# A two-block token kernel: the residual rows of the first block enter its output banks through an fp32 identity matmul, and the second norm reads them there

## Chip, cores and metric

The kernel runs on one core of one Trainium2 chip. The metric is the device time of one execution in microseconds (us). The engines are called as the profile calls them: PE (TensorE), ACT (ScalarE), DVE (VectorE), POOL (GpSimd) and SP (SyncE). PSUM is the memory that the PE writes its results to (here eight banks of 128 partitions x 512 fp32 columns); SBUF is the working memory.

## What is computed

1024 tokens with 256 channels go through two residual blocks. In the first, each token uses one of four experts, picked by its token id; in the second, eight routed experts (top 2) and a shared one work on the result of the first.

```
x = x + _L0_xattn_ref(_layernorm(x, axis=-1), itok_BxS_13_99985, ctx_2048, ctx_2048, ctx_2048)
x = x + _L0_ffn_ref(_layernorm(x, axis=-1), L0_ffn_gate_w, ...)
# first block, for each expert e of 4:
g = jax.nn.silu(einsum('bsd,fd->bsf', h, W[e]));  u = einsum('bsd,fd->bsf', h, W[e])
y = einsum('bsf,df->bsd', g * u, W[e]);  out = where(expert_ids == e, y, out)
```

The change concerns only the sum x + y that closes the first block, and the layer norm that opens the second.

## The kernel before

The tokens are sorted by expert and cut into eight tiles of 128 rows. DVE counts them (`sort_tokens`, L751 to L783), the PE adds the counts up (L1177 to L1179) and turns them into an order (L1183), and POOL gathers the rows of `x` in that order, one indirect DMA for each tile, into `xs` (L499). `xs` holds the residual rows from here to the end.

**First block.** For each tile DVE takes mean and variance (`statistics`, L816), ACT subtracts the mean (`center`, L554, into `xn`), the PE transposes the tile (`turn("x", t)`, L1198), and ACT and DVE split it in two parts of lower precision (`halve_x`, L571 and L854), since every product is done as three passes of such parts. `SEQ` has eleven pairs of a tile and an expert: the eight tiles, with three more for tiles in which two experts meet, at slots 5 to 7. For each pair q the PE multiplies up (`up1`), ACT and DVE form silu(g)·u (L590, L869), the PE transposes it (`turn("h", q)`) and multiplies down (`down1`). The results add up in `yall`, four PSUM banks; tile t has half t % 2 of bank t // 2. Because tiles and pairs add at different times, the four banks are first set to zero by matmuls with a block of zeros:

```python
pe.wait_ge(zeroed, 1)
pe.wait_ge(consts, 2)
for b in range(4):
    nc.tensor.matmul(yall[:, b], ones[:], zeros, start=True, stop=True)   # L1246
sort_tokens()
```

The PE program takes its work in a fixed order, written out in the loop at L1256 to L1268: the transposes of tiles 0 and 1 with short runs of idle matmuls behind them (`warm`, L1173), then in each round q `up1(q)`, the transposes of the tiles in `X_AT[q]`, `turn("h", q-1)` and `down1(q-2)`. The tiles 2 and 3 are turned in round 0, 4 to 7 in rounds 1 to 4.

**Second norm.** `statistics2(t)` on DVE works on a pair of tiles, one bank: it adds the bank to `xs` (L837), waits for itself, takes the statistics of both tiles from `xs` (L840 to L843) and writes the variance (L844). POOL raises it to the power -1/2 (L484), DVE forms the shift (`shifts`, L848), and ACT writes the normalized rows `xn` (`normalize`, L559, reading `xs`). Tiles 0 to 3 go in the last rounds of the first block; tiles 4 to 7 after the first transpose step of the second block. The semaphore `added1`, raised by L837, tells the PE that the banks may be overwritten by the second block's output (`down`, L1143).

**Second block.** `STEPS` is its order: a transpose step "t" of four tiles (L1285) for each half, the shared expert's units "us" (up, silu L661, product L1055, down), the router "r", "p", "q" between them, then 23 tiles of routed experts, then the last units and the sum. `work` is the silu and the product of a unit. Steps use two sets of PSUM banks in turn: step i may start once step i-2 is drained, so the second transpose step (step 3) waits for the product of the first unit (step 1). On ACT, the four `normalize` of tiles 4 to 7 stand ahead of the silu of that first unit (L653 ahead of L661).

Of the kernel before, what the change touches and what calls it, by code (L numbers as in the profile page):

```python
# [27 lines left out]
ALU = mybir.AluOpType  # L28
ACT = mybir.ActivationFunctionType
# [9 lines left out]
D = 256  # L39
# [128 lines left out]
def program(nc, x, ids, ctx_t, ws, wx, gate, out):  # L168
    with ExitStack() as ctx:
# [157 lines left out]
        zeroed = sem("zeroed")  # L327
# [216 lines left out]
        def _(act):  # L544
# [11 lines left out]
            def normalize(t):  # L556

                act.wait_ge(ln_ok, t + 1)
                nc.scalar.activation(xn[:, t], xs[:, t], ACT.Identity, bias=shift[:, t:t + 1],  # L559
                                     scale=rstd[:, t:t + 1]).then_inc(xn_ok, 1)  # L560

            def split_hi(n):
# [38 lines left out]
            for q in range(NP + 1):  # L601
# [18 lines left out]
                if q == NP:  # L620
                    normalize(2)
                    normalize(3)
            act.wait_ge(g_in, 16)
            nc.scalar.copy(g_hi, g_raw[:]).then_inc(ghi_ok, 1)
# [15 lines left out]
            def step(i):  # L640
# [7 lines left out]
                if kind == "t":  # L648
# [3 lines left out]
                    if h == 0:  # L652
                        for t in range(TH, NT):  # L653
                            normalize(t)
                elif kind == "us":
                    if u >= 2:
# [80 lines left out]
        def _(dve):  # L737
# [96 lines left out]
            def statistics2(t):  # L834

                b = t // 2
                nc.vector.tensor_tensor(xs[:, t:t + 2], yall[:, b].rearrange("p (t d) -> p t d", t=2),  # L837
                                        xs[:, t:t + 2], ALU.add).then_inc(added1, 1)
                dve.wait_ge(added1, b + 1)
                nc.vector.bn_stats(st[:, t], xs[:, t])  # L840
                link(nc.vector.bn_stats(st[:, t + 1], xs[:, t + 1]))
                nc.vector.bn_aggr(mv[:, t], st[:, t])
# [291 lines left out]
        def _(pe):  # L1134
# [40 lines left out]
            def sort_tokens():  # L1175
# [8 lines left out]
                last.then_inc(tok_mm, 1)  # L1184

            def turn(what, i):

# [54 lines left out]

            pe.wait_ge(zeroed, 1)
            pe.wait_ge(consts, 2)
            for b in range(4):
                nc.tensor.matmul(yall[:, b], ones[:], zeros, start=True, stop=True)  # L1246
            sort_tokens()
# [7 lines left out]
            at_y = [nc.tensor.snap(r, min_val=0, max_val=(NT - 1) * D) for r in regs1[NT:]]  # L1255
            for t in range(X_FIRST):  # L1256
                turn("x", t)
                warm(WAIT_TILE)
            pe.wait_ge(clo_ok, E1)
            for q in range(NP + 2):  # L1260
                if q < NP:
                    up1(q)
                for t in X_AT.get(q, ()):
                    turn("x", t)
                if 1 <= q <= NP:
# [183 lines left out]
```

## Time and profile before

| | |
|---|---|
| median of 3 timed runs | 190.67 us (189.6, 190.67, 190.75) |
| the profiled execution | 189.63 us, of which the span of the profile is 187.9 us |
| busy share | PE 78%, DVE 63%, ACT 48%, POOL 38% |
| mean granted PE clock | 0.891 of full speed |

The span runs from the first to the last instruction of the trace; 1.73 us of the execution lie around it. Times in a row of the trace are in us from the span's start. A busy PE is not a PE at its peak: a row of matmuls carries the tail of the last one, so that the distance between the starts of two rows is what a matmul costs in a row of them.

### The profile page before, as it was taken

The page shows a single profiled execution, that of the slowest core. Times are in us where ns is not written, and L with a number is a line of the kernel's source. Part 1 is how long each engine was busy: PE and PEld are TensorE (multiplying, and loading weights), DVE is VectorE, ACT ScalarE, POOL GpSimd, SP SyncE. Part 2 cuts the span into 40 slices and gives each one's busy share as a digit, 9 for nine tenths or more (in the row PEclk, how much of TensorE's full clock was granted, in tenths as well). Part 3 has the DMA queues.
Part 4 walks back from the last instruction along what each step waited for, and adds up shares of the span by engine and source line. Part 5 has one row for each costly group of instructions (what it writes and reads, how often), then busy time and mean ns, then how long its engine had stood idle before and what let it go on. Part 6 is the DMA issues. An engine that isn't in the chain of part 4 may idle for free.

```text
span 187.9 us, 3378 instructions
## 1 busy us (share of the span) xinstructions
PE 146.1 (78%) x1012; PEld 131.3 (70%) x1012; DVE 119.2 (63%) x361; ACT 90.3 (48%) x211; POOL 71.2 (38%) x94
## 2 busy tenths in 40 slices
PE   4966489797268889999559969999999999994000
PEld 2964378796166679889357769999999998883000
DVE  3975456686917588678897588656654654168900
ACT  3605354656152668329810354656554755179400
POOL 4175510400110200000006757787777766405460
PEclk9999756999955999999975999999999999999555
DMA  4546100016300099542221323323343320094120
GB/s 118 192 86 229 53 28 0 3 57 196 133 0 3 0 285 311 162 133 64 92 109 54 91 84 91 108 87 99 91 100 83 112 105 7 2 312 187 59 95 17
DMA packets 8018, 18.97 MB, mean 101 GB/s; under 512 B 1887, under 2 KB 2912, under 8 KB 8002
## 3 DMA queue, kind: packets, MB, share of 16 engines
q1 hardware_dynamic: 5026, 11.55, 19.2%
q0 software_dynamic: 2976, 7.22, 13.2%
q8 instruction: 9, 0.15, 0.3%
q14 instruction: 7, 0.06, 0.1%
HBM read 14.56 MB, written 5.11 MB: 105 GB/s over the span
## 4 chain that ended last, share of the span: by engine, by line
PE 55%; DVE 19%; ACT 10%; issue 6%; DMA 4%; POOL 2%; POOLq 1%; ACTq 0%; DVEq 0%
PE tp L1136 19%; PE yall L1136 15%; PE z L1136 9%; PE yall L1361 3%; PE z L1164 3%; DMA xs<-x_in_dram,tok 2%; ACT yall L732 2%; DMA stage<-ws_dram 2%; POOL out_dram L539 2%; DVE work L1055 2%; DVE xt_lo L854 1%; DVE ws_lo L812 1%; DVE st L816 1%; ACT xn L554 1%; DVE xr L949 1%
## 5 line engine op out<-in xcount | busy, mean ns | idle before, releaser
L1136 PE MATMUL yall<-w_hi,h_hi 128*128 (+1 forms) x68 | 22.1, 332 | 5.4 <-ACT h_hi L577 5.4
L529 POOL DMA_INDIRECT rows_out<-yp,row x23 | 22.9, 997 | 8.7 <-issue 5.2
L492 POOL DMA_INDIRECT xr<-rows_in,src x9 | 9.2, 1026 | 38.5 <-DVE src L1046 36.1
L484 POOL TENSOR_TENSOR rstd<-ve,half_neg 128x2 f32<-128x2 f32 x8 | 5.6, 706 | 37.7 <-DVE ve L844 25.7
L1136 PE MATMUL yall<-w_lo,h_hi 128*128 (+1 forms) x68 | 19.1, 287 | 0.0
L1095 DVE TENSOR_TENSOR hp<-sp_,tp 128x176 f32<-128x176 f32 x23 | 7.8, 337 | 17.0 <-ACT sp_ L693 16.9
L661 ACT ACTIVATE work<-z 128x512 f32<-128x512 f32 (+1 forms) x12 | 7.1, 594 | 22.2 <-PE tp L1136 21.9
L1136 PEld LDWEIGHTS yall<-w_hi,h_hi 128*128 128x128 f32 x68 | 13.4, 197 | 5.7 <-ACT h_hi L577 5.6
L492 POOL DMA_INDIRECT stage<-rows_in,src x14 | 13.7, 977 | 5.6 <-issue 3.7
L1055 DVE TENSOR_TENSOR work<-work,tp 128x512 f32<-128x512 f32 x10 | 6.9, 687 | 13.9 <-ACT work L661 8.6
L1136 PE MATMUL tp<-w_hi,h_hi 128*128 x46 | 15.3, 333 | 0.0
L1136 PE MATMUL tp<-w_lo,h_hi 128*128 x46 | 14.8, 323 | 0.0
L1136 PEld LDWEIGHTS yall<-w_lo,h_hi 128*128 128x128 f32 x68 | 13.5, 198 | 0.0
L706 ACT COPY yp<-yall 128x256 f32<-128x256 f32 x23 | 8.6, 372 | 9.7 <-DMA rows_out<-yp,row 6.4
L693 ACT ACTIVATE sp_<-tp 128x176 f32<-128x176 f32 x23 | 7.3, 319 | 12.1 <-PE tp L1136 12.1
L1136 PE MATMUL yall<-ws_hi,h_hi 128*128 128x256 f32 (+1 forms) x48 | 13.1, 304 | 0.0
L539 POOL DMA_INDIRECT out_dram<-xs,tok x8 | 7.8, 971 | 12.5 <-DVE xs L1126 8.7
L1136 PE MATMUL yall<-ws_lo,h_hi 128*128 128x256 f32 (+1 forms) x48 | 12.5, 290 | 0.0
L1136 PE MATMUL z<-xt_hi,ws_hi 128*128 128x512 f32 x24 | 11.0, 459 | 0.8 <-ACT xt_hi L651 0.8
L1136 PE MATMUL yall<-w_hi,h_lo 128*128 (+1 forms) x45 | 11.5, 296 | 0.0
L812 DVE TENSOR_TENSOR w_lo<-stage,w_hi 128x1216 fp32r<-128x1216 f32 x8 | 11.4, 1420 | 0.1
L499 POOL DMA_INDIRECT xs<-x_in_dram,tok x8 | 8.4, 1049 | 7.2 <-DVE tok L783 5.3
(219 smaller groups left out, 455.1 us busy)
## 6 DMA issues: line engine op xcount, KB each, us to landing
stage<-wx_dram SPq DMA_DIRECT2D x8, 608.0 KB, 3.9
stage<-ws_dram SPq DMA_DIRECT2D x6, 384.0 KB, 3.5
stage<-rows_out SPq DMA_DIRECT2D x3, 512.0 KB, 4.6
stage<-ctx_t_dram SPq DMA_DIRECT2D x4, 256.0 KB, 4.2
rows_in<-xn SPq DMA_DIRECT2D x2, 512.0 KB
xr<-rows_out SPq DMA_DIRECT2D x1, 512.0 KB, 7.0
rows_out<-yp,row POOLq DMA_INDIRECT x23, 2.4
stage<-rows_in,src POOLq DMA_INDIRECT x14, 3.0
```

The lines of the kernel that those rows point to most:

```text
L492: nc.gpsimd.indirect_dma_start(out=row_buf(j), out_offset=None, in_=rows_in, in_offset=bass.IndirectOffsetOnAxis(ap=src[:, j:j + 1].bitcas ...
L499: nc.gpsimd.indirect_dma_start(out=xs[:, t], out_offset=None, in_=x, in_offset=bass.IndirectOffsetOnAxis(ap=tok[:, t:t + 1].bitcast(U32), ...
L529: nc.gpsimd.indirect_dma_start(out=rows_out, out_offset=bass.IndirectOffsetOnAxis(ap=row[:, j:j + 1].bitcast(U32), axis=0), in_=yp[:, j % ...
L539: nc.gpsimd.indirect_dma_start(out=out, out_offset=bass.IndirectOffsetOnAxis(ap=tok[:, t:t + 1].bitcast(U32), axis=0), in_=xs[:, t], in_of ...
L661: nc.scalar.activation(sg[rows(u), u % 2], s[0][0:n], ACT.Silu).then_inc(silu_ok, 1)
L693: nc.scalar.activation(sp_[:, j % 2], slot[j % 2][1][:, 0:F2], ACT.Silu).then_inc(sp_ok, 1)
L706: nc.scalar.copy(yp[:, j % YP], yb[j % 2][:, 0]).then_inc(yp_ok, 1)
L812: nc.vector.tensor_tensor(lo, raw, hi.bitcast(F32), ALU.subtract).then_inc(lo_ok, 1)
L1055: nc.vector.tensor_tensor(hf[rows(u), u % 2], sg[rows(u), u % 2], b[rows(u)], ALU.mult).then_inc(drained, 1)
L1095: nc.vector.tensor_tensor(hp[:, j % 2, 0:F2], sp_[:, j % 2], slot[j % 2][1][:, F2:2 * F2], ALU.mult).then_inc(hp_ok, 1)
L1136: return nc.tensor.matmul(ps, lhs, rhs, start=start, stop=stop, skip_group_check=True)
L1164: last = nc.tensor.transpose(slot[j % 2][0][:, k * P:k * P + P], row_buf(j)[:, k * P:k * P + P], ident[:])
```

## The change

The zeroing matmuls are gone. In their place `residual(t)` on the PE adds the gathered rows of tile t into its half of the bank, as a matmul of `xs[:, t]` (moving, 256 columns, fp32) with the fp32 identity. It stands ahead of `turn("x", t)` in each of the eight places. The first one of a bank has the start flag; all later matmuls add. So the bank holds x + y at the end of the first block, DVE's add is gone, the second norm's statistics and `normalize` read the bank, and ACT copies the bank into `xs` (`keep_rows`), which now raises `added1`.

```diff
             def normalize(t):
                 act.wait_ge(ln_ok, t + 1)
-                nc.scalar.activation(xn[:, t], xs[:, t], ACT.Identity, bias=shift[:, t:t + 1],
+                nc.scalar.activation(xn[:, t], yflat[:, t * D:(t + 1) * D], ACT.Identity, bias=shift[:, t:t + 1],
                                      scale=rstd[:, t:t + 1]).then_inc(xn_ok, 1)
+            def keep_rows(b):
+                nc.scalar.copy(xs[:, 2 * b:2 * b + 2], yall[:, b].rearrange("p (t d) -> p t d", t=2)).then_inc(added1, 1)
...
                 if q == NP:
                     normalize(2)
                     normalize(3)
+            keep_rows(0)
+            keep_rows(1)
             act.wait_ge(g_in, 16)
...
                     if h == 0:
                         for t in range(TH, NT):
                             normalize(t)
+                        keep_rows(2)
+                        keep_rows(3)
...
             def statistics2(t):
                 b = t // 2
-                nc.vector.tensor_tensor(xs[:, t:t + 2], yall[:, b].rearrange("p (t d) -> p t d", t=2),
-                                        xs[:, t:t + 2], ALU.add).then_inc(added1, 1)
-                dve.wait_ge(added1, b + 1)
-                nc.vector.bn_stats(st[:, t], xs[:, t])
-                link(nc.vector.bn_stats(st[:, t + 1], xs[:, t + 1]))
+                nc.vector.bn_stats(st[:, t], yall[:, b, 0:D])
+                link(nc.vector.bn_stats(st[:, t + 1], yall[:, b, D:2 * D]))
...
+            def residual(t):
+                pe.wait_ge(x_in[t], 16)
+                add(yflat[:, t * D:(t + 1) * D], ident[:], xs[:, t], start=t % 2 == 0)
...
-            pe.wait_ge(zeroed, 1)
             pe.wait_ge(consts, 2)
-            for b in range(4):
-                nc.tensor.matmul(yall[:, b], ones[:], zeros, start=True, stop=True)
             sort_tokens()
...
             for t in range(X_FIRST):
+                residual(t)
                 turn("x", t)
                 warm(WAIT_TILE)
...
                 for t in X_AT.get(q, ()):
+                    residual(t)
                     turn("x", t)
```

On the PE the order changes at the start and at each tile's transposes. Before, from the first instruction on (`tp` and `z` are PSUM banks, `counts` the counts by expert):

```order
L1246 MATMUL yall<-xr,ones 128x512 [waits consts,zeroed]
L1246 MATMUL yall<-xr,ones 128x512 x3
L1177 MATMUL tp<-counts,ones 128x4 [waits counted]
L1178 MATMUL tp<-counts,upper 128x4
L1179 MATMUL tp<-counts,ones 128x5
L1173 MATMUL z<-upper,ones 128x128 x30
```

Now, in the same place:

```order
L1182 MATMUL tp<-counts,ones 128x4 [waits counted,consts]
L1183 MATMUL tp<-counts,upper 128x4
L1184 MATMUL tp<-counts,ones 128x5
L1178 MATMUL z<-upper,ones 128x128 x30
L1188 MATMUL z<-xr 128x8 [waits hot1_ok]
```

The three count matmuls are now the first thing that the PE does. Further down, a round of the first block now reads so (here `up1(3)`'s last two matmuls, tile 6's rows, its transposes, then those of a pair):

```order
L1141 MATMUL z<-w_hi,xt_lo 128x256 [waits half_lo]
L1141 MATMUL z<-w_hi,xt_lo 128x256
L1141 MATMUL yall<-xs,ident 128x256 [waits x_in6]
L1208 MATMUL tp<-ident,xn 128x128 [waits half_lo,xn_ok]
L1208 MATMUL tp<-ident,xn 128x128
L1208 MATMUL tp<-ident,work 128x128 [waits half_lo,mul1_ok]
```

The third row is new, one in each tile's place; the others stood there before in the same order.

On ACT the end of the first block and the first transpose step of the second read so before:

```order
L559 ACTIVATE xn<-xs,shift,rstd 128x256 [waits ln_ok] x2
L624 CAST g_hl<-g_raw 128x2x10 [waits g_in]
L651 CAST xt_hi<-z0 128x512 [waits z_ok]
L651 CAST xt_hi<-tp0 128x512
L559 ACTIVATE xn<-xs,shift,rstd 128x256 [waits ln_ok] x4
L661 ACTIVATE work<-z1 128x512 [waits mul1_ok,z_ok]
```

And now:

```order
L559 ACTIVATE xn<-yall,shift,rstd 128x256 [waits ln_ok] x2
L564 COPY xs<-yall 128x512 x2
L630 CAST g_hl<-g_raw 128x2x10 [waits g_in]
L657 CAST xt_hi<-z0 128x512 [waits z_ok]
L657 CAST xt_hi<-tp0 128x512
L559 ACTIVATE xn<-yall,shift,rstd 128x256 [waits ln_ok] x4
L564 COPY xs<-yall 128x512 x2
L669 ACTIVATE work<-z1 128x512 [waits mul1_ok,z_ok]
```

Two copies stand behind tiles 0 to 3, ahead of the casts of the transpose step, and two behind tiles 4 to 7, ahead of the first unit's silu.

## Rows read from the trace of the kernel before

**Rows 1.** The chain of work that ended last, start of the span (start us, us, what)

```profile
2.37 1.86 PE yall L1246 x4
...
8.47 4.59 DMA xs<-x_in_dram,tok
```

**Rows 2.** Timeline, start: start us, us, engine, line, op, out<-in, count [idle before <-releaser]

```profile
2.88 0.23 DVE L763 TENSOR_REDUCE counts<-xr 128x9 bf16<-128x72 f32 x1
4.41 0.19 DVE L767 TENSOR_TENSOR xr<-tp,xr 128x32 f32<-128x32 f32 x1 [1.17 <-PE tp L1179]
...
4.15 3.25 PE L1173 MATMUL z<-upper,ones 128*128 128x128 bf16 x30
7.77 4.63 PE L1173 MATMUL z<-upper,ones 128*128 128x128 bf16 x80
14.58 0.44 PE L1198 MATMUL tp<-ident,xn 128*128 128x128 f32 x2 [2.18 <-ACT xn L554]
```

**Rows 3.** Timeline: the PE's transposes of tiles 2 to 7; ACT's cast of tile 6

```profile
17.59 0.44 PE L1198 MATMUL tp<-ident,xn 128*128 128x128 f32 x2 [0.41 <-ACT xn L554]
20.57 0.52 PE L1198 MATMUL tp<-ident,xn 128*128 128x128 f32 x2 [2.53 <-ACT xn L554]
23.35 0.69 PE L1198 MATMUL tp<-ident,xn 128*128 128x128 f32 x2 [0.98 <-ACT xn L554]
26.30 0.69 PE L1198 MATMUL tp<-ident,xn 128*128 128x128 f32 x2 [0.56 <-ACT xn L554]
30.12 0.63 PE L1198 MATMUL tp<-ident,xn 128*128 128x128 f32 x2
33.47 0.44 PE L1198 MATMUL tp<-ident,xn 128*128 128x128 f32 x2 [0.79 <-ACT xn L554]
...
31.12 0.37 ACT L571 CAST xt_hi<-tp 128x256 fp32r<-128x256 f32 x1
```

**Rows 4.** Timeline of the PE: the transpose step and a product's passes

```profile
54.92 1.06 PE L1285 MATMUL z<-ident,xn 128*128 128x128 f32 x4
55.77 1.06 PE L1285 MATMUL tp<-ident,xn 128*128 128x128 f32 x4
...
27.99 0.41 PE L1136 MATMUL yall<-w_hi,h_hi 128*128 x1
28.20 0.41 PE L1136 MATMUL yall<-w_lo,h_hi 128*128 x1
```

**Rows 5.** Timeline of DVE, ACT and PE: second norm of tiles 0 to 3

```profile
47.97 0.68 DVE L837 TENSOR_TENSOR xs<-yall,xs 128x512 f32<-128x512 f32 x1
48.68 0.43 DVE L840 BATCH_NORM_STATS2 st<-xs 128x6 f32<-128x256 f32 x1
51.87 0.16 DVE L848 SCALAR_TENSOR_TENSOR shift<-mv,rstd 128x2 f32<-128x2 f32 x1
...
53.32 1.10 ACT L559 ACTIVATE xn<-xs,shift,rstd 128x256 f32<-128x256 f32 x2
...
53.47 0.58 PE L1136 MATMUL yall<-w_hi,h_hi 128*128 x1 [5.42 <-ACT h_hi L577]
```

**Rows 6.** The same engines: second norm of tiles 4 to 7, to the next transposes

```profile
56.86 0.59 ACT L651 CAST xt_hi<-z 128x512 fp32r<-128x512 f32 x1 [2.35 <-PE tp L1285]
62.85 2.10 ACT L559 ACTIVATE xn<-xs,shift,rstd 128x256 f32<-128x256 f32 x4 [4.91 <-DVE shift L848]
64.86 0.57 ACT L661 ACTIVATE work<-z 128x512 f32<-128x512 f32 x1
...
66.62 0.66 PE L1285 MATMUL z<-ident,xn 128*128 128x128 f32 x4 [1.38 <-DVE work L1055]
```

**Rows 7.** Timeline: one operation read from PSUM and from SBUF

```profile
58.16 0.68 DVE L1002 TENSOR_TENSOR xt_lo<-tp,xt_hi 128x512 fp32r<-128x512 f32 x1
67.95 0.68 DVE L915 TENSOR_TENSOR h_lo<-work,h_hi 128x512 fp32r<-128x512 f32 x1
```

**Rows 8.** Windows: PE, PEld, DVE, ACT, POOL busy (count), granted clock, DMA share, GB/s

```profile
51.00:52.00 1.00, 0.00 (x0) 0.00 (x0) 0.86 (x6) 0.00 (x0) 0.00 (x0) 0.76 0.05 19
```

## Prediction

> **What bounds the kernel now.** I read the chain of work that ended last first, then the timelines of the places that the change touches, then windows for the granted clock. The chain starts with the four zeroing matmuls: the PE is in them from 2.37 to 4.23 us, and the gathers, with everything behind them, hang on the sort that follows [rows 1]. In the first block the chain hops between DVE, ACT and PE. Ahead of most tile transposes the PE stands idle for the centred rows [rows 3]. At 48 us the PE runs out of work and waits 5.42 us [rows 5]: DVE sums and takes statistics of tiles 0 to 3, POOL makes the power, ACT normalizes. The same happens with tiles 4 to 7: the PE has units to do meanwhile, but ACT has its four normalizations in front of the first unit's silu at 64.86, and the next transposes come only at 66.62, after 1.38 us of idle PE [rows 6]. From there to the end the chain is PE for the most part, so what is gained by 66.62 should be kept. The PE's share of busy time (78%) is not what decides here; these three pauses are.
>
> **Term 1, the start.** The counts are ready on DVE at 2.88 + 0.23 = 3.11, but DVE continues with them only at 4.41 [rows 2], since the PE must finish the zeroing at 4.23. Without it: 3.11, about 0.1 to reach the PE, about 0.25 for three tiny matmuls, 0.1 back: 3.56. Gain 0.85, with 0 and 1.12 (4.23 - 3.11) as ends. I take 0.85, because the gathers are issued at 8.47 directly behind this chain [rows 1], and the 30 idle matmuls at 4.15 [rows 2] move forward with it. The PE then wakes up 0.8 us later. The 30 idle matmuls cost 3.25 / 30 = 0.108 us each, the 80 behind them 4.63 / 80 = 0.058, so they are at the two clock levels, 1.2 and 2.4 GHz. If the rise stays some five us behind the first matmul, it comes about 0.8 us late against the program: some 15 of the 80 cost 0.05 more, 0.8 us in all, inside the 2.18 us for which the PE idles before tile 0 [rows 2]. Cost nothing.
>
> **Term 2, the eight identity matmuls.** No row shows an fp32 product of 256 columns. An fp32 transpose of 128 columns costs (55.77 - 54.92) / 4 = 0.21 us at the lower clock, just what a pass of 256 columns of the split products costs (28.20 - 27.99 = 0.21) [rows 4]. So fp32 data cost two passes. Ends: one pass (0.21 at 1.2 GHz, 0.11 at 2.4) and, if the fp32 stationary side doubles it once more, four (0.85 and 0.43). I take four, as both operands are fp32 and the row nearest in kind already doubles for one.
>
> (The Trainium skill, page "FP8 and Floating Point Precision", section "TensorE Precision Notes", says that a true fp32 product goes four times through the array; no row of this trace tests it. By it the price would be the upper end.)
>
> What is hidden: `x_in` has landed before each, since the centred rows that the transposes wait for are made from it. Tile 0 lies in the 2.18 us of idle. Tile 1 has no idle behind its `warm`, but what it pushes back by 0.2 to 0.4 us (`up1(0)`) is met by ACT, which is busy with centring and a cast at that time. Tiles 2 to 7 have 0.41, 2.53, 0.98, 0.56, 0 and 0.79 us of idle before them [rows 3], against 0.43, 0.43, 0.85, 0.85, 0.85 and 0.43 us of cost (tiles 4 to 6 at the lower clock: their two transposes read 0.63 to 0.69 us instead of 0.44). Excess on the PE: 0.02 + 0 + 0 + 0.29 + 0.85 + 0 = 1.16. Not all of it reaches the path. For tile 6 ACT's cast starts at 31.12, while the transposes end at 30.75 [rows 3]: 0.85 later is 31.60, so the cast slips by 0.48, and the idle time before tile 7 (0.79) takes part of that. I take 0.3 us lost, with 0 and 1.2 as ends.
>
> **Term 3, second norm, tiles 0 to 3.** DVE's add takes 48.68 - 47.97 = 0.71 us until the statistics start, its wait for itself included, and there are two before the first shift at 51.87 [rows 5]. So the shift, the normalizations, the PE's next product (53.47) and the transpose step move forward by 1.42. POOL's power of tiles 0 and 1 runs beside DVE's second pair, as before. The statistics now read PSUM. A subtraction of 512 columns reads 0.68 us with one operand in PSUM and 0.68 us with all of them in SBUF [rows 7], so I take no cost for the place; ends -0.1 and +0.25.
>
> (The Trainium skill speaks against the change here: in the page "VectorE: DVE Perf Modes", section "The TRN2 errata — SBUF-src ops pay a fixed extra latency per instruction", its table gives a VectorE operation from PSUM 120 cycles of fixed cost and one from SBUF 58, at 0.96 GHz. An estimate from it: 0.065 us for each of eight statistics, 0.5 us in all, and the whole gain would be 1.9 instead of 2.4. The pair of rows 7 does not show that difference, so the sum goes by the rows.)
>
> The two new copies of 512 columns on ACT stand between the normalizations and the casts of the transpose step. The cast of 512 columns from PSUM takes 0.59, about 0.5 start to start [rows 6]. The last normalization ends at 54.42 [rows 5], so at 53.0 now; copies to 54.0; the step's casts come at 56.86 - 1.42 = 55.44 [rows 6]. 1.4 us of slack: free, as long as the PE does that step at the lower clock.
>
> **Term 4, tiles 4 to 7.** Again two adds less on DVE: the first shift, and ACT's four normalizations behind it, begin another 1.42 earlier, 2.84 in all: 62.85 becomes 60.01 [rows 6]. They take 2.1 and end at 62.1. Then the two copies, about 1.0, and the silu starts at 63.1 instead of 64.86: 1.8 earlier, of which 1.42 are term 3. So this half gives only 0.4: the copies take 1.0 back, since they stand ahead of the silu. Its inputs are there: with term 3 the PE has the first unit ready at about 61. Behind the silu come the product on DVE and the transposes, 66.62 - 1.8 = 64.8. By then the PE is through the second unit, which used to end 1.38 before 66.62 and now ends 1.42 earlier, at 63.8: it still waits, for the same thing. The released banks (`added1`) are asked for later than the copies end.
>
> **Sum.** -0.85 + 0.3 - 1.42 - 0.4 = -2.4 us (-2.37 rounded). The profiled execution took 189.63, of which 187.9 are span; it becomes 187.3. That execution is 1.04 below the median of the runs shown (190.67), which lie at two levels, 189.6 and 190.7. A new median may land at either, 187.3 or 188.3; I give 187.8. About 1% is what a measurement of this kernel can tell from no change, 1.9 us.
>
> **Rivals.**
> *The clock stays up.* The PE's idle time at 48 us shrinks from 5.42 to about 4.0, and the granted clock fell within the window 51 to 52, mean 0.76 [rows 8], 3.5 us into it. If it now stays at 2.4 GHz, the six-matmul product and the transpose step need 1.7 us less; but then ACT's copies and the small cast (end at about 54.2) hold the casts, and 1.2 remain. Total -3.6: 186.0 to 187.1. For it: the drop came late in the pause. Against: 4.0 is still longer than 3.5.
> *Most is eaten.* The statistics cost more from PSUM (0.5) and the identity matmuls reach the path with 0.9 rather than 0.3: -2.4 + 0.5 + 0.6 = -1.3, so 188.3 to 189.4, about no change. For it: six of the eight matmuls stand in a block in which the three engines hand work to each other with little room. Against: rows 7, and the idle times of rows 3.
> *Slower.* One mechanism: each identity matmul costs twice what I take (weight loads between passes that nothing hides, 1.7 us at 1.2 GHz and 0.85 at 2.4). Excess over rows 3: 0.44 + 0 + 0.7 + 1.1 + 1.7 + 0.1 = 4.0, with some 0.5 for tile 1: 4.5. Against a gain of 0.85 + 1.42 + 0.4 = 2.7 this is +1.8: 191.4 to 192.5. It turns at about 1.3 us a matmul at the lower clock. Against: no row shows such an unhidden load.
> *It does not shorten the start.* If the first gather lands when it did, term 1 is void: -1.5, 188.1 to 189.2. Against: its 4.59 us follow its issue.
>
> **Chances.** Forecast 0.52 (own range 186.6 to 188.9); clock stays up 0.15; most eaten 0.18; start not shortened 0.08; slower 0.07. Predicted 187.8. The range reaches down over the clock case and up over the eaten one, 185.9 to 189.9. Faster by over 1% (below 188.8): most of the forecast, the clock case and a part of the start case: 0.68. Within 1%: 0.25. Slower by over 1%: 0.07.
>
> **What would show it.** The count matmuls at about 3.2 us and the first gather at 7.6; an identity matmul of 0.43 at full clock, from start to start; idle before tile 3 still over 1 us; the first shift of tiles 0 to 3 about 2.5 us behind DVE's last weight split instead of 3.90 (51.87 - 47.97); the copies on ACT at 0.5 each, and the silu behind them; the PE's second transpose step 2.4 us earlier. Wrong: a transpose of tile 5 to 7 more than a microsecond behind its centred rows, a statistic above 0.5 us, or a gap of the PE that is new behind 65 us.

## Result: 188.46 us against 190.71, and what the profile after shows

In 20 timed runs of each kernel the median is 188.46 us (186.19 to 190.29) for the changed kernel and 190.71 us (189.32 to 192.08) for the kernel before; the ratio is 0.984, 95% interval 0.980 to 0.988. This ratio leaves out as slow the seven of the changed kernel's twenty runs that took over 189 us, and none of the kernel before; over all runs the gain is 1.2%, in medians and in means, and that is the figure to keep. The forecast was 187.8 us in 185.9 to 189.9.

The profiled execution of the changed kernel (189.53 us, span 187.8, mean clock 0.907) is one of these seven, hardly faster than the profiled one of before (189.63, span 187.9). So a second profile of the same kernel stands beside it; its span is 185.0. Milestones, in us from the start of the span:

| milestone | before | after | after, second profile |
|---|---|---|---|
| first statistics on DVE | 13.09 | 12.57 | 11.45 |
| second norm begins (before: the add) | 47.97 | 47.38 | 46.48 |
| PE's second transpose step | 66.62 | 63.64 | 62.75 |
| routed experts begin | 109.64 | 107.61 | 106.62 |
| last expert product | 157.48 | 157.38 | 154.59 |
| span | 187.9 | 187.8 | 185.0 |

The distances between these rows are the result. Against before, the second profile has -1.64 at the start, +0.15 in the first block, -2.38 in the second norm, +0.85 from there to the experts, +0.13 in the experts, 0 behind them: -2.9. The first profile has -0.52, -0.07, -2.39, +0.95, +1.93, 0: -0.1. The second norm gave the same in both; what differs is the start and the experts, where no line was changed.

The start, from the timelines of PE, DVE and POOL of the first profile, as in [rows 1 and 2]:

```profile
3.30 0.16 PE L1182 MATMUL tp<-counts,ones 128*128 128x4 bf16 x1 [3.30 <-DVE counts L771]
...
3.63 0.19 DVE L775 TENSOR_TENSOR xr<-tp,xr 128x32 f32<-128x32 f32 x1 [0.35 <-PE tp L1184]
...
7.69 1.14 POOL L499 DMA_INDIRECT xs<-x_in_dram,tok  x1 [4.57 <-DVE tok L791]
...
12.57 0.43 DVE L824 BATCH_NORM_STATS2 st<-xs 128x6 f32<-128x256 f32 x1 [0.97 <-DMA xs<-x_in_dram,tok]
...
12.62 0.67 PE L1141 MATMUL yall<-xs,ident 128*128 128x256 f32 x2 [1.00 <-DMA xs<-x_in_dram,tok]
```

The counts are asked for at 3.30, the first gather is issued at 7.69 instead of 8.47, and 0.05 us behind the first statistics the PE reads the same tile with the identity matmul. (The profile writes one such matmul of 256 columns as x2.)

The identity matmul's price, and a transpose still waiting for its centred rows, from the PE's timeline:

```profile
16.70 0.59 PE L1141 MATMUL yall<-xs,ident 128*128 128x256 f32 x2
17.13 0.38 PE L1208 MATMUL tp<-ident,xn 128*128 128x128 f32 x2
...
20.03 0.44 PE L1208 MATMUL tp<-ident,xn 128*128 128x128 f32 x2 [2.09 <-ACT xn L554]
```

From start to start it is 17.13 - 16.70 = 0.43 us at 2.4 GHz, and the pause before tile 3 is still 2.09 us long (2.53 in [rows 3]).

Second norm, tiles 0 to 3, from the timelines of DVE, ACT and PE; the rows answer to [rows 5] and [rows 6]:

```profile
47.38 0.42 DVE L845 BATCH_NORM_STATS2 st<-yall 128x6 f32<-128x256 f32 x1
...
49.85 0.16 DVE L853 SCALAR_TENSOR_TENSOR shift<-mv,rstd 128x2 f32<-128x2 f32 x1
...
51.21 1.04 ACT L559 ACTIVATE xn<-yall,shift,rstd 128x256 f32<-128x256 f32 x2
52.12 1.09 ACT L564 COPY xs<-yall 128x512 f32<-128x512 f32 x2
...
51.38 0.58 PE L1141 MATMUL yall<-w_hi,h_hi 128*128 x1 [3.92 <-ACT h_hi L581]
...
54.77 0.58 ACT L657 CAST xt_hi<-z 128x512 fp32r<-128x512 f32 x1 [1.45 <-PE tp L1294]
```

From the start of the norm to the first shift it is 2.47 us instead of 3.90. The copies end at 53.2 and ACT still sits idle for 1.45 us ahead of the cast: they cost nothing here. The PE's pause is 3.92 us instead of 5.42.

Second norm, tiles 4 to 7, on ACT, DVE and PE:

```profile
59.33 2.02 ACT L559 ACTIVATE xn<-yall,shift,rstd 128x256 f32<-128x256 f32 x4 [3.48 <-DVE shift L853]
61.24 1.07 ACT L564 COPY xs<-yall 128x512 f32<-128x512 f32 x2
62.18 0.63 ACT L669 ACTIVATE work<-z 128x512 f32<-128x512 f32 x1
...
62.90 0.69 DVE L1060 TENSOR_TENSOR work<-work,tp 128x512 f32<-128x512 f32 x1 [1.65 <-issue]
...
62.97 0.61 PE L1141 MATMUL tp<-xt_lo,ws_hi 128*128 128x512 f32 x2
63.64 0.66 PE L1294 MATMUL z<-ident,xn 128*128 128x128 f32 x4
```

The silu starts 2.68 us earlier than before (64.86 in [rows 6]). The PE goes into the transposes at 63.64, straight from its second unit, which ends at 62.97 + 0.61 = 63.58. The pause of 1.38 us that stood in [rows 6] is gone. But the transposes still stand behind DVE's product, which ends at 62.90 + 0.69 = 63.59, 0.05 us ahead of them, as it did before (65.88 + 0.69 = 66.57, against 66.62). From DVE's and the PE's timelines before:

```profile
65.88 0.69 DVE L1055 TENSOR_TENSOR work<-work,tp 128x512 f32<-128x512 f32 x1 [1.10 <-PE tp L1136]
...
67.59 0.39 PE L1136 MATMUL yall<-ws_hi,h_hi 128*128 128x256 f32 x1
```

And after, from the waits between 63 and 65 us (engine, line and what it waited for: us in all, times, longest; PEld is the PE's weight load) and the PE's timeline:

```profile
PEld z L1294 <- DVE work L1060: 0.5, 1, 0.5
...
64.96 0.39 PE L1141 MATMUL yall<-ws_hi,h_hi 128*128 128x256 f32 x1 [0.22 <-ACT h_hi L644]
```

The last row is the first down product, at 64.96 instead of 67.59: it waits for ACT's cast of the hidden rows. Measured from the start of the norm it comes 17.58 us behind it instead of 19.62. So of the 2.39 us that were gained at the transposes 2.04 are left at the next product.

Where it was lost again, first by windows around the router (PE, PEld, DVE, ACT, POOL busy, then granted clock, DMA share, GB/s); before:

```profile
90.00:95.00 5.00, 1.74 (x8) 1.09 (x6) 4.73 (x5) 3.67 (x5) 0.00 (x0) 1.00 0.34 109
95.00:100.00 5.00, 4.17 (x30) 3.85 (x31) 4.77 (x11) 0.62 (x1) 0.39 (x1) 0.59 0.07 26
```

and after:

```profile
90.00:95.00 5.00, 1.95 (x22) 1.95 (x23) 4.87 (x7) 2.01 (x3) 0.00 (x0) 0.63 0.39 125
95.00:100.00 5.00, 5.00 (x16) 4.00 (x15) 4.39 (x13) 0.00 (x0) 2.56 (x3) 0.50 0.11 31
```

The PE is idle for most of 90 to 95 in both, but the granted clock is 1.00 there before and 0.63 after, and then 0.59 against 0.50. In windows of 1 us the clock is low for 6.8 us before, from 96 on, and for 10.2 us after, from 91 on.

Then in the experts, in the first profile but not in the second. The waits in the stretch 105 to 160 us (engine, line and what it waited for: us in all, times, longest), before:

```profile
ACT yp L706 <- DMA rows_out<-yp,row: 6.4, 5, 1.6
```

and after:

```profile
ACT yp L714 <- DMA rows_out<-yp,row: 6.7, 4, 3.1
```

And ACT's and the PE's timelines after, where the longest of these waits ends:

```profile
145.17 0.37 ACT L714 COPY yp<-yall 128x256 f32<-128x256 f32 x1 [3.06 <-DMA rows_out<-yp,row]
...
146.19 0.44 PE L1370 MATMUL yall<-ident,hp 128*128 128x128 f32 x2 [1.37 <-DVE hp L1100]
```

A result of an expert tile goes from PSUM into one of four buffers (`yp`) and from there out by an indirect DMA. ACT waited 3.06 us for a buffer, and the PE ran dry 1 us later.

### The profile page after: what moved, and what is told of

Read it like the earlier page. It is cut to its first block, busy times and chain, and to the rows that moved or that the text cites. A ratio compares the mean times of both kernels' runs of the same rounds, so it can differ in the third digit from the quotient of the medians.

```text
span 187.8 us, 3402 instructions
## 1 busy us (share of the span) xinstructions
PE 145.7 (78%) x1024; PEld 130.3 (69%) x1024; DVE 116.7 (62%) x357; ACT 92.1 (49%) x215; POOL 71.9 (38%) x94
## 4 chain that ended last, share of the span: by engine, by line
PE 34%; DVE 20%; ACT 13%; issue 12%; POOL 9%; DMA 8%; POOLq 1%; ACTq 0%; DVEq 0%
PE yall L1141 11%; PE tp L1141 10%; PE z L1141 7%; POOL stage L492 4%; POOL rows_out L529 4%; DMA xs<-x_in_dram,tok 3%; DMA rows_out<-yp,row 2%; ACT yall L740 2%; DMA stage<-ws_dram 2%; ACT work L669 2%; POOL out_dram L539 2%; DVE xt_lo L859 1%; DVE ws_lo L820 1%; DVE st L824 1%; ACT xn L554 1%
## 5 line engine op out<-in xcount | busy, mean ns | idle before, releaser
L492 POOL DMA_INDIRECT xr<-rows_in,src x9 | 10.0, 1110 | 39.2 <-DVE src L1051 36.8
L714 ACT COPY yp<-yall 128x256 f32<-128x256 f32 x23 | 8.6, 374 | 10.5 <-DMA rows_out<-yp,row 6.7
L1141 PE MATMUL tp<-w_hi,h_lo 128*128 x46 | 11.1, 322 | 0.0
```

Source lines behind the costliest of these rows:

```text
L492: nc.gpsimd.indirect_dma_start(out=row_buf(j), out_offset=None, in_=rows_in, in_offset=bass.IndirectOffsetOnAxis(ap=src[:, j:j + 1].bitcas ...
L714: nc.scalar.copy(yp[:, j % YP], yb[j % 2][:, 0]).then_inc(yp_ok, 1)
L1141: return nc.tensor.matmul(ps, lhs, rhs, start=start, stop=stop, skip_group_check=True)
```

## Experiments

Twelve experiments ran, with ten kernels; ratios are to the kernel before on the same chip, with 95% intervals. Each diff is against the kernel named.

**1. The changed kernel with the zeroing kept at the start.** It takes the shortened start away.

```diff
-                add(yflat[:, t * D:(t + 1) * D], ident[:], xs[:, t], start=t % 2 == 0)
+                add(yflat[:, t * D:(t + 1) * D], ident[:], xs[:, t])
...
+            pe.wait_ge(zeroed, 1)
             pe.wait_ge(consts, 2)
+            for b in range(4):
+                nc.tensor.matmul(yall[:, b], ones[:], zeros, start=True, stop=True)
             sort_tokens()
```

> The changed kernel with the four zeroing matmuls put back at the start of the PE's program, and the identity matmuls adding onto the zeroed banks. My theory (the start is worth what the first gather moves): 0.5 to 0.8 us slower than the changed kernel, so a ratio to the kernel before of about 0.987 to 0.989; in the trace the first gather back at about 8.5 us and the first statistics at about 13.1. Rival (the start is hidden because the first gather lands at its own time): no difference from the changed kernel, ratio about 0.984.

Measured: 0.989 (0.982 to 0.996), median 189.45. First statistics at 13.14, second norm 16.27 us long (to the transposes), as in the changed kernel. The median is 1.0 us above the changed kernel's, which would fit what the sum took for the start. But the intervals overlap, and experiment 4, whose start is the same, comes out 0.6 us below the changed kernel: the times do not price the start.

**2 and 3. The kernel before with the zeroing moved,** first behind the count matmuls, then behind the sort's last matmuls. The diff is that of the second:

```diff
                 last.then_inc(tok_mm, 1)
+                for b in range(4):
+                    nc.tensor.matmul(yall[:, b], ones[:], zeros, start=True, stop=True)
...
-            for b in range(4):
-                nc.tensor.matmul(yall[:, b], ones[:], zeros, start=True, stop=True)
             sort_tokens()
```

> The kernel before, with its zeroing matmuls moved behind the three count matmuls, nothing else of the change. My theory: 0.5 us faster than the kernel before (ratio 0.997), the first gather at 7.7 us, the first statistics at about 12.6, and the whole first block moved by that 0.5. Rival (the sort is not on the path): ratio 1.000. If the PE's later rise to the higher clock mattered, it would show as a slower first block than in the changed kernel.

> The kernel before with its zeroing matmuls behind the sort's last matmuls, in place of where they stood; nothing else of the change. In the first try they stood ahead of the 30 idle matmuls and pushed these, and with them the sort, back by 1.7 us; here nothing on the sort's path waits for them. My theory (the zeroing at the start is a term of its own): first gather at 7.7 us, first statistics at 12.6 or 11.5, 0.5 to 1.6 us faster than the kernel before, ratio 0.992 to 0.997. Rival: the zeroing costs nothing where it stood, ratio 1.000.

Measured: 0.998 (0.995 to 1.002) and 0.996 (0.993 to 1.000), medians 190.19 and 190.37. The first attempt missed its aim. The PE's timeline:

```profile
3.45 1.87 PE L1181 MATMUL yall<-xr,ones 128*128 128x512 bf16 x4
5.11 2.89 PE L1173 MATMUL z<-upper,ones 128*128 128x128 bf16 x30
7.83 0.35 PE L1185 MATMUL z<-xr 128*128 128x8 f16 x8
```

The zeroing now pushes the 30 idle matmuls back, and the sort's own matmuls stand behind these. The gather came at 8.68, not earlier than 8.47. In the second attempt it did come early, on POOL:

```profile
7.63 1.15 POOL L499 DMA_INDIRECT xs<-x_in_dram,tok  x1 [4.50 <-DVE tok L783]
```

and on the PE:

```profile
14.27 0.41 PE L1200 MATMUL tp<-ident,xn 128*128 128x128 f32 x2 [0.99 <-ACT xn L554]
```

The first statistics were at 11.44, 1.65 us earlier than before, but the first transposes only 0.31 us earlier (14.58 in [rows 2]): the PE is in its idle matmuls until 13.27 and spends 0.99 us more until it starts. The row names ACT's centred rows for these 0.99 us, but they were done at 12.87. And the second norm is reached at 48.02, as before (47.97). In this profile the early gather is worth nothing at the second norm: the PE's idle matmuls and, behind them, the block take it back.

**4. No identity matmuls,** zeroing kept as in experiment 1.

```diff
             for t in range(X_FIRST):
-                residual(t)
                 turn("x", t)
...
                 for t in X_AT.get(q, ()):
-                    residual(t)
                     turn("x", t)
```

> As the kernel with the zeroing put back, and without the eight identity matmuls; it leaves out the residual sum of the first block, so that the second block works on the first block's output alone. My theory: the identity matmuls lie in the PE's idle time, so this takes the same time as the kernel with the zeroing put back, within 0.3 us, or a little more, since the PE's clock falls again at 20 us in the first block as it did before the change. Rival (the identity matmuls cost path time, 0.3 to 1.2 us): faster than that kernel by that much.

Measured: 0.986 (0.981 to 0.991), median 187.88. That is 1.6 us below experiment 1, as the rival would have it, though the intervals of the ratios overlap. The profiles do not put it down to the matmuls: their spans differ by 1.4 us (186.1 against 187.5), and the experts alone by 1.6 (47.88 against 49.47, a matter of the buffers, see experiments 8 and 9). In the first block the kernel without them is not faster but slower: from the first statistics to the second norm 34.96 us against 34.69 with the matmuls, and from the first to the fourth product on DVE 13.07 against 12.57 (12.90 in the kernel before, 12.57 in the changed one). The windows show why; without the identity matmuls:

```profile
20.00:25.00 5.00, 3.92 (x17) 3.63 (x18) 2.42 (x9) 1.66 (x5) 2.29 (x3) 0.50 0.19 52
25.00:30.00 5.00, 4.32 (x21) 3.65 (x19) 2.56 (x12) 3.08 (x8) 0.71 (x1) 0.51 0.00 0
```

and with them (experiment 1):

```profile
20.00:25.00 5.00, 3.28 (x22) 2.58 (x22) 2.43 (x10) 2.12 (x5) 2.70 (x3) 1.00 0.19 52
25.00:30.00 5.00, 3.19 (x21) 2.30 (x20) 2.56 (x12) 3.08 (x8) 0.71 (x1) 1.00 0.00 0
```

The two kernels differ in these matmuls alone. With them in its pauses the PE keeps 2.4 GHz, and does more instructions in less busy time; without them it falls to 1.2 GHz, as it does in the kernel before (0.58 and 0.50 in the same windows). The other profiles bear it out, with one exception. Of the eight with the identity matmuls seven have the clock at 1.00 from 12 to 36 us and take 12.56 to 12.61 us from the first to the fourth product; in experiment 5 it is low for 3.4 us and they take 12.81. All six without them have 10 to 14 us of low clock there and take 12.82 to 13.08.

**5. The second norm undone:** DVE copies the bank into `xs`, all the rest reads `xs`, and ACT copies nothing. Start and identity matmuls stay.

```diff
-                nc.vector.bn_stats(st[:, t], yall[:, b, 0:D])
-                link(nc.vector.bn_stats(st[:, t + 1], yall[:, b, D:2 * D]))
+                nc.vector.tensor_copy(xs[:, t:t + 2], yall[:, b].rearrange("p (t d) -> p t d", t=2)).then_inc(added1, 1)
+                dve.wait_ge(added1, b + 1)
+                nc.vector.bn_stats(st[:, t], xs[:, t])
+                link(nc.vector.bn_stats(st[:, t + 1], xs[:, t + 1]))
```

> The changed kernel, but DVE copies each bank into the row buffer ahead of the statistics, which with the normalizations read that buffer as before; ScalarE's copies are gone. Undoes terms 3 and 4 and leaves the start and the identity matmuls. My theory: the DVE copy of 512 columns takes what the sum took (0.6 to 0.7 us, four times), so about 1.8 to 2.3 us slower than the changed kernel, ratio 0.994 to 0.997. Rival (the gain comes from the clock or the start, not from DVE's sums): ratio stays at about 0.984 to 0.988.

Measured: 1.000 (0.996 to 1.004), more lost than was expected. The whole gain is gone, though this kernel keeps the other parts: the start and the identity matmuls by themselves show no gain in the time. DVE's timeline:

```profile
47.93 0.68 DVE L841 COPY xs<-yall 128x512 f32<-128x512 f32 x1
48.65 0.43 DVE L843 BATCH_NORM_STATS2 st<-xs 128x6 f32<-128x256 f32 x1
...
51.84 0.16 DVE L851 SCALAR_TENSOR_TENSOR shift<-mv,rstd 128x2 f32<-128x2 f32 x1
```

and the PE's:

```profile
66.58 0.66 PE L1292 MATMUL z<-ident,xn 128*128 128x128 f32 x4 [1.36 <-DVE work L1058]
```

3.91 us to the shift and 1.36 us of idle PE ahead of the transposes: [rows 5] and [rows 6] once more, within 0.04 us. So the second norm's gain is the DVE pass, copy or add, that is gone from ahead of the statistics; who makes the sum does not matter. (Its profile has a long wait in the experts too, see below.)

**6. The changed kernel again,** for a second profile: 0.983 (0.977 to 0.989).

> The changed kernel itself, as the reference of this group: ratio about 0.984, with runs spread over some 4 us. In a profiled run without a late scatter the expert tiles keep the two us of lead that they start with.

Its first gather, issued at 7.64, landed 2.9 us later, at 10.5, instead of 4.85 us as in the first profile. Nobody takes it up at once: DVE is in its weight splits (L756) until 11.45, where the first statistics start, and the PE in its idle matmuls until 12.23. The PE's timeline then has:

```profile
13.22 0.67 PE L1141 MATMUL yall<-xs,ident 128*128 128x256 f32 x2 [0.99 <-issue]
```

**7. The copies of tiles 4 to 7 behind the silu.** The forecast blamed these for 1.0 us.

```diff
-                        keep_rows(2)
-                        keep_rows(3)
...
                     pending.append(u)
                     u += 1
+                    if u == 1:
+                        keep_rows(2)
+                        keep_rows(3)
```

> The changed kernel with ScalarE's two copies of tiles 4 to 7 behind the first unit's silu instead of ahead of it. The sum's own step 4 (the copies take back 1.0 us) says: silu, product and the PE's second transpose step 0.9 us earlier, ratio 0.979. Rival, read from the changed kernel's trace (the PE has only just finished the second unit when the transposes start, so it is the PE that decides there): transposes at the same time, within 0.2 us of the changed kernel.

Measured: 0.985 (0.981 to 0.989), the changed kernel's own. ACT's timeline:

```profile
60.00 0.60 ACT L667 ACTIVATE work<-z 128x512 f32<-128x512 f32 x1
60.48 1.08 ACT L564 COPY xs<-yall 128x512 f32<-128x512 f32 x2
...
63.01 0.65 ACT L644 CAST h_hi<-work 128x512 fp32r<-128x512 f32 x1
```

and the PE's:

```profile
61.92 0.60 PE L1295 MATMUL z<-ident,xn 128*128 128x128 f32 x4
...
63.72 0.39 PE L1142 MATMUL yall<-ws_hi,h_hi 128*128 128x256 f32 x1 [0.76 <-ACT h_hi L644]
```

The silu came 0.93 us earlier (13.87 us behind the start of the norm instead of 14.80) and the transposes 0.48 (15.79 instead of 16.27), between theory and rival. DVE's product now ends 0.55 us ahead of the transposes, so here it is the PE's second unit that decides. But the PE then waits 0.76 us for the cast `h_hi`, which stands behind the copies and the second unit's silu. Its first down product is 17.59 us behind the norm, the very distance of the second profile of the changed kernel (64.07 - 46.48).

**8 and 9. Eight result buffers instead of four for the expert tiles,** in the changed kernel, twice. The four more lie in the silu's buffer, which is free then; tiles 0 to 15 go round eight, the rest round four.

```diff
+        def y_at(j):
+            return j % (2 * YP) if j < 16 else j % YP
...
-                if j >= YP:
-                    act.wait_ge(back[j % YP], 16 * (j // YP))
-                nc.scalar.copy(yp[:, j % YP], yb[j % 2][:, 0]).then_inc(yp_ok, 1)
+                if y_uses(j):
+                    act.wait_ge(back[y_at(j)], 16 * y_uses(j))
+                nc.scalar.copy(y_buf(j), yb[j % 2][:, 0]).then_inc(yp_ok, 1)
```

> The changed kernel with eight instead of four buffers for the routed experts' results (the first sixteen tiles use them). Theory: POOL needs 2.6 us for a gather and a scatter and the PE 2.0 us for a tile, so POOL falls behind and ScalarE waits for a buffer, and a late scatter costs up to 3 us in some runs: with eight buffers ScalarE's waits for scatters nearly go, the fast runs stay the same or gain up to 0.5 us, the slow ones come down, the median falls by 0.5 to 1.5 us and the spread shrinks. Rival (the spread is the PE's clock or the DMA, not the ring): median and spread as for the changed kernel.

> The changed kernel with eight result buffers, again, beside the next one: ratio 0.9725, all expert tiles in 47.25 us as before, spread 1 us.

**10 and 11. The same in the kernel before,** twice.

> The kernel before with the same eight buffers. Theory of the ring: the kernel before has the same waits, so it gains about as much as the changed kernel does, ratio 0.993 to 0.998, and the change's own worth shows as about 2.5 us between the two kernels with eight buffers. Rival (only the changed kernel runs into the ring): ratio 1.000.

> The kernel before with eight result buffers, again. What is open is why the change looked like 4.4 us between the two kernels with eight buffers and 2.7 with four. Theory A: in the kernel before, the PE falls to the lower clock in the first block, sometimes early (two such spells in the profile of the last run, which took 1.1 us longer there), and the identity matmuls keep it up; then this run shows a spell in the first block again and a median near 190.3. Theory B: chance of the runs; then the median comes to about 188.5 to 189.5, as the difference in the profiles' second norm and start (2.4 and 0.5 to 1.6) would have it.

Measured, changed kernel: 0.973 (0.969 to 0.977) and 0.974 (0.970 to 0.978), medians 185.91 and 186.00, all twelve runs within 185.57 to 186.56. Kernel before: 0.995 (0.992 to 0.999) and 0.995 (0.992 to 0.999), medians 190.35 and 190.36, within 188.62 to 191.46. The wait for a buffer is no longer among the waits of the stretch; the first rows of that view, changed kernel with eight buffers:

```profile
DVE hp L1114 <- ACT sp_ L713: 16.3, 22, 0.9
ACT sp_ L713 <- PE tp L1155: 16.2, 23, 3.3
...
ACT yp L726 <- PE yall L1155: 2.7, 12, 0.6
```

The experts take 47.25 to 47.30 us in all five profiles with eight buffers, that of experiment 12 included, 47.84 to 48.13 in the five with four buffers and no long wait, and 49.47 to 49.77 in the four with one. What tells the last two apart is when one scatter lands, the tenth of 23:

| profiles | tenth scatter lands behind its issue | longest wait for a buffer | experts |
|---|---|---|---|
| four buffers: before, experiments 2, 3, 6 | 2.5 to 2.7 us | 1.3 to 1.7 us | 47.84 to 48.13 us |
| four buffers: experiment 4 | not in the trace | 1.5 us | 47.88 us |
| four buffers: first after, experiments 1, 5, 7 | 4.1 to 4.3 us | 2.8 to 3.1 us | 49.47 to 49.77 us |
| eight buffers: experiments 8, 9, 12 | 4.0 to 4.3 us | none | 47.25 to 47.26 us |
| eight buffers: experiments 10, 11 | 2.7 to 2.8 us | none | 47.25 to 47.30 us |

In the first profile after it was issued at 140.77 and landed 4.3 us later, at 145.1, and ACT went on at 145.17. The same late landing costs nothing with eight buffers. So the four buffers explain what the first profile lost in the experts and most of the changed kernel's spread of 4 us, and eight are worth more to the changed kernel (1%) than to the kernel before (0.5%).

Of the two theories in experiment 11, A fits: the median is 190.36, and the profile has 10.2 us of low clock in the first block again, where the changed kernel with eight buffers has none.

**12. Eight buffers, and the copies of tiles 4 to 7 behind the casts of the second transpose step.** Against experiment 8:

```diff
                         for t in range(TH, NT):
                             normalize(t)
+                    else:
                         keep_rows(2)
                         keep_rows(3)
```

> The changed kernel with eight result buffers, and ScalarE's copies of tiles 4 to 7 behind the casts of the second transpose step, where ScalarE was idle for about 1 us. With the copies only behind the first silu the transposes came 0.5 us earlier, but the first down product waited for ScalarE's cast of the hidden rows and started at the same time as before. Theory: that cast now comes 0.5 to 0.6 us earlier, and the kernel is 0.5 us faster than with eight buffers alone (ratio 0.970). Rival: the PE's second unit (or the PE's clock further on) decides, no difference, ratio 0.9725.

Measured: 0.978 (0.973 to 0.983), median 186.91, 1.0 us more than without the move. The first down product came 17.49 us behind the norm instead of 17.60, so 0.11 us was gained; from there to the experts it took 42.80 us instead of 42.15, with 10.2 us of low clock in place of 6.8. The idea that the copies stood in the way fell for good: without them ACT's second silu waits 0.77 us for the PE's second unit.

## Why the forecast came out right, and where its steps did not

The time lies 0.7 us above the forecast and inside the range. Point by point:

**Term 1 (-0.85).** The gather moved by 0.78 us, the mechanism being as described; what this is worth in time no run shows cleanly (experiments 1, 4 and 5). The time that follows has two more parts that the sum lacked. The landing of the first gather varies: 4.85 us behind its issue in the first profile (first statistics at 12.57), 2.9 in the second, where DVE's weight splits set the first statistics (11.45). And where it is early, the idle matmuls hold the PE: the forecast took them to "cost nothing", which is true only for a late gather. (The 80 of them took 4.63 us in the first profile, as before, and 5.26 in the second; the later rise of the clock that the forecast assumed can show only there.) The first product on DVE moved from 18.36 to 17.82 and to 17.13 in the two profiles: 0.54 and 1.23 us gained where the statistics gained 0.52 and 1.64.

**Term 2 (+0.3).** The price was right: 0.43 us from start to start at 2.4 GHz. (The Trainium skill, page "FP8 and Floating Point Precision", section "TensorE Precision Notes", says four passes; the trace agrees: [rows 4] give 0.21 us for a pass of 256 columns at 1.2 GHz, so some 0.11 at 2.4, four times which is the 0.43.) The sign of the effect was wrong. The term took tiles 4 to 6 at the lower clock, as the rows of before showed them, and did not ask what the eight matmuls do to the clock; experiments 1 and 4 show that they keep it at 2.4 GHz through the first block. Instead of 0.3 us lost, 0.3 to 0.5 us is gained up to the fourth product. Part of it is given back at the block's end: the whole block is 0.27 us shorter with the matmuls than without, in one profile of each. That is hardly more than two profiles of one kernel differ by (34.81 and 35.03 for the changed one), so at the block's end the gain is not shown, only that nothing is lost.

**Term 3 (-1.42).** 3.90 became 2.47: -1.43. The statistics from PSUM take 0.42 us against 0.43 from SBUF, and the normalizations 2.02 us for four against 2.10. (In the Trainium skill, page "VectorE: DVE Perf Modes", section "The TRN2 errata — SBUF-src ops pay a fixed extra latency per instruction", the table spoke for +0.065 us a statistic, an estimate, and a whole gain of 1.9. The statistics do not show it: the measurement decides.) The copies found the room that was said, with 1.45 us to spare.

**Term 4 (-0.4).** Here the forecast was too small: at the transposes the half gave 2.39 - 1.43 = 0.96 us. The mechanism is as described, silu, product, transposes, and the transposes do stand behind the product, 0.05 us after its end as before. Two sizes were off. The silu came 2.09 us earlier, measured from the start of the norm, instead of 1.76: the normalizations and the two copies took 1.91 and 0.94 us from start to start where the sum had 2.1 and 1.0, and the first normalization came 2.93 earlier instead of 2.84. And DVE's product had waited 0.45 us behind the end of the silu before and waits 0.09 now, which the term did not have: 0.30 us more from silu to product. Together that is 2.39. The PE was to be done with the second unit 1.0 us ahead of the transposes and is done 0.01 ahead of the product's end, since it ends only 1.07 us earlier measured from the norm (17.27 against 16.20) and not 1.42. So a still earlier silu helps the transposes only in part, as experiment 7 shows. "The copies take 1.0 back" is right for the silu (0.93 in experiment 7), half right for the transposes (0.48), and fails at the down product (nothing, and 0.11 in experiment 12), where ACT's cast and the PE's second unit are next in line.

**"From there to the end the chain is PE for the most part, so what is gained by 66.62 should be kept."** This was the costly mistake, in three places. First, 0.35 us went at once, between the transposes and the first down product (1.32 us instead of 0.97), to ACT's cast. Second, from the down product to the experts the profiles fall in two groups, by the length of the low clock there. Nine with 6.8 us of it take 41.90 to 42.31 us, among them the kernel before (42.05) and experiments 1, 7, 8 and 9, which have the changed norm. Four with 10.2 us take 42.55 to 42.80: both profiles of the changed kernel and experiments 4 and 12. (Experiment 3, whose norm is as before, takes 42.93; it has a second low spell, from 66 to 70 us.) So this part, 0.5 to 0.6 us in the two profiles after, goes with the clock, and the changed norm is found with either length. Third, in the experts up to 1.9 us went in some profiles. There, POOL needs 2.6 us for a gather and a scatter:

```profile
127.77 1.01 POOL L529 DMA_INDIRECT rows_out<-yp,row  x1 [0.30 <-issue]
129.09 0.98 POOL L492 DMA_INDIRECT stage<-rows_in,src  x1 [0.30 <-issue]
130.38 1.01 POOL L529 DMA_INDIRECT rows_out<-yp,row  x1 [0.30 <-issue]
```

(POOL's timeline of the changed kernel), while the 23 tiles have 47.25 / 23 = 2.05 us each. With four buffers there is no room for the tenth scatter to land late. That some scatter does is nothing special:

```profile
DMA to landing us min/median/max: 2.1/2.4/4.3
```

(the scatters of the first profile after; those of the kernel before have 2.1/2.4/4.5, but the late ones are the first and the sixth, 4.1 and 4.5 us, and ACT's longest wait is 1.6 us). The row that warned was there before the change, 6.4 us of ACT waiting for buffers in five waits, and was not read, because nothing of the change touched it.

**The rivals.** *The clock stays up* in the second norm did not happen there: with 3.92 us of idle PE the granted clock fell between 50 and 51 us (mean 0.68), a microsecond earlier than in [rows 8], the norm itself being 0.6 earlier. It did happen in the first block, for a reason not thought of. *Most is eaten* named the wrong places: neither the statistics nor the identity matmuls cost anything, and what was eaten was eaten behind the change. *Slower* is out by the 0.43. *The start is not shortened* is out by the gather at 7.69, though experiment 3 shows that an early gather gives at most 0.4% (0.996, interval up to 1.000) on its own.

So -0.5 to -1.6 (start), about 0 (block), -2.4 (second norm), +0.9 (from its transposes to the experts), +0.1 to +1.9 (experts) stand where the sum had -0.85, +0.3, -1.4 - 0.4, 0 and 0. The second norm was understood; that the total is right is luck, because errors of both signs met. With eight buffers the change is worth 190.35 - 185.91 = 4.4 us by medians (profiles: 188.6 - 184.0 = 4.6 and 187.7 - 184.2 = 3.5), without them 2.3 to 2.7.

**Open.** Why the tenth scatter lands late in seven of nine profiles of kernels with the identity matmuls or the new norm and in none of the five of the kernel before and its variants; chance isn't excluded with so few. Why the first gather lands anywhere from 2.9 to 4.85 us behind its issue. Why the kernel before, with eight buffers too, varies by 2.3 to 2.8 us from run to run. Why the low spell before the experts lasts 6.8 us in some profiles and 10.2 in others; no run took it away, so its price is read from profiles alone. What the shorter start is worth.

The best version is the changed kernel with eight result buffers: 0.973 and 0.974 of the kernel before.

## What to carry to other kernels

A sum that a wide DVE pass makes ahead of a norm can be had from the PE, where it falls into the PE's pauses: the gain is the DVE pass, once for each one ahead of the wait (here 2 x 0.71 us, twice, of which 2.4 us were had at the next transposes and 2.0 at the product behind them). Before a saving is carried through to the end, look at each later stage for a ring of buffers on which an engine already waits; there one late transfer turns into a wait, and a few more buffers gave 1% here. Work put into an engine's pauses may pay for itself by the clock, so price it with and without.

## What the runs showed of the hardware that was not expected

- Eight matmuls of 0.43 us in the pauses of the PE kept its granted clock at 1.00 in two windows of 5 us, where without them it was 0.50 and 0.51 (experiments 1 and 4); the PE's busy time there fell from 3.92 and 4.32 us to 3.28 and 3.19 in spite of the added work. The clock stayed up in seven of eight profiles with these matmuls and in none of six without.
- The first indirect gather of the same program landed 4.85 us behind its issue in one execution and 2.9 in another.
- After its run of idle matmuls the PE stood 0.99 us with all inputs there before its first real instruction (experiments 3 and 6), a cost that a late gather hides.
- An indirect scatter of 128 rows landed 2.4 us behind its issue in the median, but thirteen of fourteen profiles had one or more that took 3.9 to 4.6 us. Only when it was the tenth, with four buffers, did it stall ACT, for 2.8 to 3.1 us.
